# A state-space layer with a quantized MLP on 8 cores: diagonal matrices of B read from a DRAM image drawn by two-byte transfers, in place of VectorE products

**Trace summary.** The page is one execution under the profiler, slowest core; times in us unless marked ns, Lnnn a source line. Parts: engine busy times, 40 slices in busy tenths (PEclk is TensorE's granted clock), DMA queues, the critical chain, the costliest instruction groups (busy, mean ns, idle before and its releaser), DMA issues. The chain is left out here.

```text
span 3097.7 us, 64736 instructions; the slowest of 8 cores (3061.5 to 3097.7 us)
## 1 busy us (share of the span) xinstructions
PE 2050.4 (66%) x24030; PEld 1368.1 (44%) x24030; DVE 2617.3 (84%) x2662; ACT 2289.1 (74%) x3135; POOL 1799.9 (58%) x1553
## 2 busy tenths in 40 slices
PE   1223389997899735666666666574676766777776
PEld 0122255554444424555555555562444433444443
DVE  6988767665888789988998998997999999999984
ACT  6978855554555547899899889895888886877771
POOL 6989822111444363334434534505999998999993
PEclk9999999999999856686676676666989897888878
DMA  5768644446433200100100000005210113221212
GB/s 203 239 194 258 213 147 150 137 135 227 161 124 118 108 31 19 37 20 19 37 19 20 28 29 20 19 2 88 86 35 23 34 34 72 68 71 53 67 43 107
DMA packets 113883, 270.83 MB, mean 87 GB/s; under 512 B 35008, under 2 KB 39392, under 8 KB 111520
## 3 DMA queue, kind: packets, MB, share of 16 engines
q1 hardware_dynamic: 100832, 221.77, 22.7%
q0 software_dynamic: 12736, 44.83, 4.7%
HBM read 185.82 MB, written 80.74 MB: 86 GB/s over the span
## 5 line engine op out<-in xcount | busy, mean ns | idle before, releaser
L1656 DVE TENSOR_TENSOR_SCAN s_hb<-s_ab,h_sb,s_psu 128x768 f32<-128x768 f32 (+1 forms) x512 | 819.1, 1660 | 67.1 <-PE s_psu L1442 49.5
L1227 DVE SCALAR_TENSOR_TENSOR pf_E<-pf_E,pf_psu 128x1344 f32<-128x1344 f32 x512 | 776.6, 1551 | 90.2 <-ACT pf_E L1170 43.2
L1697 POOL TENSOR_TENSOR s_hcb<-s_hb,s_Crep 128x768 bf16<-128x768 f32 (+1 forms) x512 | 766.2, 1526 | 50.8 <-DVE s_hb L1656 46.6
L1170 ACT ACTIVATE pf_E<-pf_D,A_sb 128x1344 f32<-128x1344 f32 x512 | 705.1, 1425 | 92.3 <-DVE pf_E L1227 88.7
L1110 PE MATMUL pf_psu<-pf_Bd,pf_dxT 128*128 128x64 bf16 x10752 | 545.3, 220 | 286.8 <-DVE pf_E L1227 282.6
L1110 PEld LDWEIGHTS pf_psu<-pf_Bd,pf_dxT 128*128 128x128 bf16 x10752 | 488.0, 116 | 364.3 <-issue 362.7
L1617 ACT ACTIVATE s_ab<-s_dt,A_sb 128x768 f32<-128x768 f32 (+1 forms) x512 | 439.2, 871 | 47.9 <-DVE s_hb L1656 46.3
L1442 PE MATMUL s_psu<-s_Bd,s_dxT 128*128 128x64 bf16 x5632 | 282.8, 204 | 198.2 <-DVE s_hb L1656 190.4
L1180 POOL TENSOR_SCALAR pf_dt<-pf_dt 128x512 f32<-128x512 f32 x96 | 127.2, 1325 | 469.9 <-ACT pf_dt L1135 468.4
L1442 PEld LDWEIGHTS s_psu<-s_Bd,s_dxT 128*128 128x128 bf16 x5632 | 242.2, 105 | 342.7 <-issue 328.1
L1452 PE MATMUL s_psy<-s_hcb,eye_sb 128*128 128x512 bf16 (+2 forms) x1024 | 271.6, 358 | 18.6 <-POOL s_hcb L1697 18.1
(11 more groups left out here) (149 smaller groups left out, 3939.0 us busy)
## 6 DMA issues: line engine op xcount, KB each, us to landing
w_xl<-x_pre SPq DMA_DIRECT2D x42, 512.0 KB, 5.4
sxc<-c_xc SPq DMA_DIRECT2D x48, 448.0 KB, 2.5
pf_xct<-sxc SPq DMA_DIRECT2D x16, 1344.0 KB, 6.7
w_x<-wg SPq DMA_DIRECT2D x22, 512.0 KB, 4.6
w_xl<-x_own SPq DMA_DIRECT2D x22, 512.0 KB, 5.0
w_x<-wu SPq DMA_DIRECT2D x22, 512.0 KB, 3.9
w_x<-wdn SPq DMA_DIRECT2D x16, 512.0 KB, 4.8
f_wl<-inwT POOLq DMA_DIRECT2D x16, 512.0 KB, 5.0
```

Source lines behind the costliest of these rows:

```text
L1170: act.activation(out=Eb[k % 4][:], in_=Db[et % 2][:, t0:t0 + CW], func=AF.Exp, scale=A_sb[:, col:col + 1])._wait_ge(b_cs.sem, et + 1).then ...
L1227: v.scalar_tensor_tensor(Eb[k % 4][:], Eb[k % 4][:], 1.0, ps_u[k % 2][:, 0:CW], ALU.mult, ALU.mult, accum_out=acc[:, col, c:c + 1])._wait_ ...
L1656: v.tensor_tensor_scan(hb[k % 4][:, 0:width(w)], ab[k % 4][:, 0:width(w)], ps_u[k % 2][:, 0:width(w)], h0_sb[:, col:col + 1], ALU.mult, AL ...
L1697: pool.tensor_tensor(hcb[k % 4][:, 0:wd], hb[k % 4][:, 0:wd], Crep[:, n, 0:wd], ALU.mult)._wait_ge(s_h.sem, k + 1).then_inc(s_hc.up())
```

**Starting point.**

| | us |
|---|---|
| three executions | 3112.69, 3096.98, 3188.98 (median 3112.69) |
| span of the profiled execution, slowest core (7) | 3097.7 |
| spans of the odd cores 1, 3, 5, 7 | 3081.9, 3076.5, 3083.5, 3097.7 |
| spans of the even cores 0, 2, 4, 6 | 3061.5, 3064.1, 3065.5, 3063.7 |
| busy: VectorE, ScalarE, TensorE, GpSimd | 2617.3 (84%), 2289.1 (74%), 2050.4 (66%), 1799.9 (58%) |

**Reference program.**

```python
xn = _layernorm(x, axis=-1)
x = x + attn(xn, ...) + ffn(xn, ...)          # ffn: fp4 quantized linear layers

# attn, with E = 2048 channels, 16 states (NS), L = 4096 tokens
x = _rmsnorm(resid, norm_w)
skip = x @ skip_w.T
x = silu(_causal_depthwise_conv(x @ in_w.T, conv_w, conv_b))
A = -jnp.exp(A_log)
delta = softplus(x @ wd1.T @ wd2.T + wd2_b)
Bm = x @ wb.T
Cm = x @ wc.T
def step(h, inp):
    xt, dt, bt, ct = inp
    A_bar = jnp.exp(dt[..., None] * A)
    h = A_bar * h + (dt * xt)[..., None] * bt[:, None, :]
    return (h, jnp.einsum('ben,bn->be', h, ct))
y = (scan(step) + x * W_D) * silu(skip)
return resid + y @ out_w.T
```

**Patch.** A DRAM tensor `sBd` is added: 64 rows (token within a block of 64) of 16 x 4096 bf16 values, with one value of padding in the diagonal view, so that a step along that view moves one row down and one column on. At the start of the projection GpSimd sets a zero tile and issues one transfer that fills the rows with zeros. Each group of the projection then has ScalarE issue 16 transfers (one for each state), which copy B from `sB` onto the diagonals, one two-byte value at a time; ScalarE waits for the group's stores of B and C first. The prefix and scan stages load the blocks from `sBd`, twice (once for each half of the partitions), in four parts of four states each. The transposes of B, their eviction and all VectorE products that made `Bd` are gone, as is the function `diagonals`, and `Bd` is laid out with the state outside the block.

```diff
@@ -110,6 +110,10 @@
     sskw = di("sskw", [ET, 128, D], BF16)
     sow = di("sow", [ET, 128, D], BF16)
     sB = di("sB", [NS, L], BF16)
+    sBd = di("sBd", [64 * (NS * L + 1)], BF16)
+    Bd_rows = sBd[0:64 * NS * L].rearrange("(t n a k) -> t n a k", n=NS, k=64, a=L // 64)
+    Bd_diag = sBd.rearrange("(t r) -> t r", r=NS * L + 1)[:, 0:NS * L].rearrange(
+        "t (n a k) -> t n a k", n=NS, k=64)
     sC = di("sC", [NS, L], BF16)
 
     sbp = lambda n, s, dt=F32: nc.alloc_sbuf_tensor(n, s, dt)
...
+        zero = sb("c3_zero", [64, L], BF16)
         ps_x = [ps(f"c3_psx{j}", [128, 2 * CH]) for j in range(3)]
         ps_a = ps("c3_psa", [DTR + 2 * NS, 2 * CH])
         c_x = Sem(nc, "c_pe_x")
...
+        st_z = Sem(nc, "c_st_zero")
+        st_d = [Sem(nc, f"c_st_diag{g}") for g in range(NG)]
+        c_z = Sem(nc, "c_pool_zero")
...
-                for n in range(NU + 3):
+                def diagonals(act, g):
+                    a0, na = groups[g][3] // 64, groups[g][2] * 2
+                    if g == 0:
+                        act.wait_ge(st_z.sem, 16)
+                    act.wait_ge(st_b.sem, 32 * (g + 1))
+                    with nc.allow_non_contiguous_dma(reason="diagonals of B"):
+                        for n in range(NS):
+                            act.dma_start(out=Bd_diag[:, n, a0:a0 + na, 0],
+                                          in_=sB[n, a0 * 64:(a0 + na) * 64].rearrange("(a t) -> t a", t=64)).then_inc(st_d[g].up(16), 16)
+
...
@@ -934,6 +952,8 @@
                         silu(act, n - 1)
                     if n >= ET + 2 and (n - 2) % ET == 0:
                         take(act, (n - 2) // ET - 1)
+                    if n >= ET + 4 and (n - 4) % ET == 0:
+                        diagonals(act, (n - 4) // ET - 1)
 
             @blk.vector
             def _(v):
@@ -967,6 +987,12 @@
                     pool.wait_ge(c_cr.sem, 5 * n + 4)
                     pool.tensor_tensor(c[:, 0:1], c[:, 0:1], tap[:, 2:3], ALU.add).then_inc(c_cr.up())
 
+                NA = (groups[-1][3] + groups[-1][2] * 128) // 64
+                pool.memset(zero[:], 0.0).then_inc(c_z.up())
+                pool.wait_ge(c_z.sem, 1)
+                pool.dma_start(out=Bd_rows[:, :, 0:NA, :].rearrange("t n a k -> t n (a k)"),
+                               in_=zero[:, 0:NA * 64].unsqueeze(1).broadcast_to((64, NS, NA * 64))).then_inc(
+                                   st_z.up(16), 16)
                 carry(pool, 0)
                 carry(pool, 1)
                 for n in range(NU):
...
         NCK = -(-T // 1536)
         CW = T // NCK
@@ -1021,7 +1012,7 @@
         pieces = [(t0, min(CH, T - t0)) for t0 in range(0, T, CH)]
         P = len(pieces)
         EX = P + 1
-        Bd = sb("pf_Bd", [128, NB, NS, 64], BF16)
+        Bd = sb("pf_Bd", [128, NS, NB, 64], BF16)
         dtile = sb("pf_dt", [128, T])
         xct = sb("pf_xct", [128, T])
         hl = sb("pf_hl", [128, NB, 2, 64], BF16)
...
-                d_sync(sp)
+                def load_diagonals(sp, c, q):
+                    a0, a1 = c * CW // 64, (c + 1) * CW // 64
+                    if q == 0:
+                        for first, last, d in drawn:
+                            if first < a1 * 64 and last > a0 * 64:
+                                sp.wait_ge(d.sem, 16 * NS)
+                    for r in range(2):
+                        sp.dma_start(out=Bd[64 * r:64 * r + 64, 4 * q:4 * q + 4, a0:a1, :].rearrange(
+                            "p n a k -> p n (a k)"), in_=Bd_rows[:, 4 * q:4 * q + 4, a0:a1, :].rearrange(
+                                "p n a k -> p n (a k)")).then_inc((b_be if c else b_bd[q]).up(16), 16)
+
                 for et in range(ET):
                     if et > 0:
                         sp.wait_ge(b_dx.sem, 3 * et)
                     sp.dma_start(out=xct[:], in_=sxc[et * 128:(et + 1) * 128, 0:T]).then_inc(
                         b_ld.up(16), 16)
+                    if et == 0:
+                        for c in range(NCK):
+                            for q in range(4):
+                                load_diagonals(sp, c, q)
 
             @blk.tensor
             def _(pe):
@@ -1101,22 +1103,23 @@
                     t0 = c * CW
                     if k >= 2:
                         pe.wait_ge(b_s.sem, k - 1)
-                    if et == 0 and n == 0:
-                        pe.wait_ge(b_bd.sem, (t0 + CW) // 64)
+                    if et == 0:
+                        if c == 0:
+                            pe.wait_ge(b_bd[n // 4].sem, 32)
+                        elif n == 0:
+                            pe.wait_ge(b_be.sem, 128)
                     if g == 0:
                         pe.wait_ge(b_Te.sem, P * (et + 1))
                     for b in range(CW // 64):
                         tb = t0 // 64 + b
                         mi = pe.matmul(ps_u[k % 2][:, b * 64:(b + 1) * 64], dxT[et % 2][:, tb, :],
-                                       Bd[:, tb, n, :], start=True, stop=True)
+                                       Bd[:, n, tb, :], start=True, stop=True)
                     mi.then_inc(b_u.up())
 
-                d_tensor(pe, ps_u[1][:].bitcast(BF16))
                 for i in range(P):
                     low_delta(pe, 0, i)
                 for i in range(P):
                     turned(pe, 0, i)
-                pe.wait_ge(d_bt.sem, 1)
                 for et in range(ET):
                     for g in range(G):
                         if et + 1 < ET and g in z_at:
...
-                def diagonal(v, tb):
-                    v.tensor_tensor(Bd[:, tb, :, :], eye2.unsqueeze(1).broadcast_to((128, NS, 64)),
-                                    bt[:, tb, :].unsqueeze(-1).broadcast_to((128, NS, 64)),
-                                    ALU.mult).then_inc(b_bd.up())
-
                 v.memset(onescol, 1.0).then_inc(b_k.up())
                 v.memset(zero1[:], 0.0).then_inc(b_k.up())
-                v.wait_ge(b_k.sem, 2)
-                d_vector(v)
-                B1 = CW // 64
                 for j in range(2):
                     v.memset(Db[j][:, T - 1:T], 0.0).then_inc(b_k.up())
-                for tb in range(B1):
-                    diagonal(v, tb)
                 v.wait_ge(b_k.sem, 4)
                 sum_delta(v, 0)
                 for et in range(ET):
@@ -1220,9 +1212,6 @@
                             sum_delta(v, et + 1)
                         k, (n, c) = et * G + g, step(et, g)
                         col = et * NS + n
-                        if et == 0 and g < NS - 2:
-                            for tb in range(B1 + g * (NB - B1) // (NS - 2), B1 + (g + 1) * (NB - B1) // (NS - 2)):
-                                diagonal(v, tb)
                         v.wait_ge(b_u.sem, k + 1)
                         v.scalar_tensor_tensor(Eb[k % 4][:], Eb[k % 4][:], 1.0, ps_u[k % 2][:, 0:CW],
                                                ALU.mult, ALU.mult,
...
 
+                def load_diagonals(sp, w, q):
+                    a0, na = tokens(w).start // 64, width(w) // 64
+                    if q == 0:
+                        for g0, g1, d in drawn:
+                            if g0 < (a0 + na) * 64 and g1 > a0 * 64:
+                                sp.wait_ge(d.sem, 16 * NS)
+                    for r in range(2):
+                        sp.dma_start(out=Bd[64 * r:64 * r + 64, 4 * q:4 * q + 4, 0:na, :].rearrange(
+                            "p n a k -> p n (a k)"), in_=Bd_rows[:, 4 * q:4 * q + 4, a0:a0 + na, :].rearrange(
+                                "p n a k -> p n (a k)")).then_inc(s_bd[q].up(16), 16)
+
                 def store_y(sp, w):
                     t0, nt = chunks[w // ET][0] // 128, width(w) // 128
                     sp.wait_ge(s_ym.sem, w + 1)
...
 
-                d_sync(sp)
                 load_x(sp, 0)
                 for q in range(4):
+                    load_diagonals(sp, 0, q)
...
                         for q in range(4):
+                            sp.wait_ge(s_u.sem, NS * w + 4 * (q + 1))
+                            load_diagonals(sp, w + 1, q)
                             sp.wait_ge(s_hc.sem, NS * w + 4 * (q + 1))
                             load_C(sp, w + 1, q)
                 store_y(sp, U - 1)
@@ -1435,12 +1433,12 @@
...
-                        pe.wait_ge(s_bd.sem, w // ET * NS + n + 1)
+                        pe.wait_ge(s_bd[n // 4].sem, 32 * (w // ET + 1 + (first > 0)))
                     if k >= 2:
                         pe.wait_ge(s_h.sem, k - 1)
                     for tb in range(width(w) // 64):
                         mi = pe.matmul(ps_u[k % 2][:, tb * 64:(tb + 1) * 64], dxT[w % 2][:, tb, :],
-                                       Bd[:, tb, n, :], start=True, stop=True)
+                                       Bd[:, n, tb, :], start=True, stop=True)
                     mi.then_inc(s_u.up())
...
             def _(v):
-                def diagonal(v, c, n):
```

(35 more changed lines are left out.)

**Estimate beforehand.** The odd cores, which end last, were taken to decide, with VectorE the busiest engine. 31 us gained in the prefix stage, nothing net in the scan stage, about 25 lost in the projection: hardly any change, 3100 us, range 3050 to 3290.

**Outcome.** Change in run time: +4.1%.

| | before | after |
|---|---|---|
| device time, median us | 3105.4 | 3234.11 |
| ratio, 95% interval | | 1.0408 (1.0377 to 1.044) |
| spans of odd cores 1, 3, 5, 7 | 3081.9, 3076.5, 3083.5, 3097.7 | 3201.4, 3235.0, 3196.0, 3213.2 |
| spans of even cores 0, 2, 4, 6 | 3061.5, 3064.1, 3065.5, 3063.7 | 3146.3, 3147.0, 3154.3, 3147.7 |

The account below looks back on a forecast made before the run.

Parts of the forecast that it names:

- the projection's term: Projection: zero fill and memset cost about 10 us, ScalarE's waits for the store of B 15 us; about 25 us lost.
- The price of a two-byte transfer: Projection: at half of 0.11 us per packet, 65,536 transfers fill all 16 engines for 230 us, about the projection's length.
- The way to the other side: Two-byte transfers cost 0.11 us, 457 us in all; ScalarE is held or prefix stage waits: 3250 us; slower by over 2% 0.38.
- Prefix stage: About 31 us gained: 8.29 us wait for transposed B at its start, 23 us of products between sums.
- Scan stage: Net nothing: 3 us back at its start, some 14 us between chunks, against about 20 us for loading 3.1 MB of diagonals.

**Why the prediction was wrong.**

It forecast 3100 us (3050 to 3290) and hardly any change; measured were 3234 us and a ratio of 1.0408. The time lies inside the wide range, but the forecast of no change failed.

- **Main cause.** ScalarE stands still while it issues bursts of 16 two-byte transfers. On the slowest core the five bursts took 130.8 us, four of them in the middle of the projection, where TensorE, VectorE and GpSimd soon wait for ScalarE, and the last one (37.1 us) at the end, where the next stage waits for it. Without the transfers the kernel took 3093.2 us instead of 3234.1; with the same transfers, one in each unit of the projection (one channel tile of one group), 3140.9 us from ScalarE and 3136.2 us from SyncE.
- **The step that failed: the projection's term.** The prediction gave the projection a loss of 25 us: 10 us for the zero fill and 15 us in which ScalarE waits for the stores of B. The time for which ScalarE is held while it issues was put at nothing in this sum. Measured on the odd cores, the projection grew by 154 us (mean). On the slowest core it was 166.7 us, from 292.6 to 459.3: 130.8 us of issuing, 12.6 us of waits ahead of the four bursts in the middle (15 us forecast), 18 us for the zero fill (10 us forecast), and 5 us left over. The zero fill's part showed as waits for the convolution's stores, which land late while the fill is in flight: 20.5 us in the kernel without the drawing.
- **The price of a two-byte transfer.** The prediction took half of the mean 0.11 us per packet, 230 us of all 16 engines. The engines' records show 1.1% of 16 engines for 66,816 packets, 8.5 ns each and 36 us of all 16 together, 6 times less. In a stretch of the first burst the engines were 29% busy, in one of the last 15%. So the mean over this kernel's packets said nothing on the two-byte ones, and the engines' busy share does not show what holds the issuer.
- **The way to the other side.** The prediction named it, ScalarE held while it issues, at 3250 us. The kind of wait was right; the reason given, DMA engines filled for 457 us, was not, and no term of a sum leads to the 3250 us, so that they lie near the measured time is luck.
- **Prefix stage.** The forecast was a gain of 31 us. 23.6 us came, by the means of the odd cores: 5.5 us at its start (8 us forecast) and 18 us between the sums, where 23 us of products went but VectorE's other waits before sums grew by 3 us (74.3 to 77.2 us; for TensorE 0.3 us before each of the sums 2 to 5 on the slowest core). The last 2 us are not explained.
- **Scan stage.** The forecast of nothing, net, held: by the means of the odd cores the first scan came 9 us sooner after the prefix stage's end (3 us forecast), and the wait for the tokens of the skip path grew by 14 us (9.0 to 23.2; 20 us forecast). Over the stage 31 us of products went, and VectorE's waits for TensorE before the scans grew by 34 us (42.4 to 76.4). From the stage's start to the last VectorE instruction 2.6 us were gained in the mean, but the cores scatter from 17 us gained to 14 us lost, so the near zero is in part chance.
- **Two parts of the drawing's cost.** With contiguous runs in place of single values, the same 80 issues on ScalarE gave 3164.9 us: about 72 us above no issues at all, and 69 us below the changed kernel. So roughly half of the drawing's price is the bare number of issues in a row with the waits ahead of them, and half is the backlog that single values build up.
- **What is left with the issues spread.** Issued by SyncE one per unit, the drawing still cost 43 us (3136.2 against 3093.2 us). VectorE's idle time at the end of the projection grew from 6.8 to 44.6 us, which is the whole 37.7 us by which this stage was longer: the last group's transfers have no work left to hide behind.

What stays open: where the backlog stands, since the engines are 15 to 29% busy in it; and why the last burst took 37.1 us on core 3 and 21.0 us on core 5. The even cores' first bursts (30 to 40 us) stand at 1205 to 1246 us of their own spans, beside the odd cores' last ones at 1196 to 1243 us; whether they hinder each other was not tried. What the lower clock behind a burst costs (0.83 in the 24 us after the first one, 0.93 before it) was not separated, nor was the tail removed in a run.

The Trainium skill, "DMA: Bandwidth & Descriptors", Rules for kernel authors, says that a strided last dimension becomes one descriptor per element. The trace agrees: 66,816 packets are 65,536 values and 16 for each of the 80 issues. The Trainium skill, same page, Anatomy of one DMA, which is about transfers issued by GpSimd, calls the cost of descriptor generation small and says "You can emit a lot of descriptors before the incremental cost shows up". The issues here come from ScalarE and SyncE: a spaced one would fit that sentence, with 0.54 us for up to 896 values; 16 in a row would not, with 19 to 37 us.

**What to carry to other kernels.**

Price a DMA by three clocks: the engines' time, the time to land, and the time for which the issuing engine stands still. A queue that is issued on a compute engine puts the last of these into that engine's program; put one issue between two pieces of its work, or issue from an engine without work, and keep bursts out of the end of a stage, where all others wait for it. Work taken from the busiest engine at a stage's start is worth only what it opens, here 5.5 us for 24 us of products.

**What was not expected of the hardware.**

- A two-byte transfer DRAM to DRAM kept a DMA engine 8.5 ns by the records, but 16 transfers of 896 values each, back to back, held the issuer for 22 to 27 us on the slowest core, 1.6 to 1.9 ns per value.
- One issue held the issuer for 0.54 us (single values, with some 3 us between issues) or 0.6 us (16 contiguous runs, back to back), so 16 of the latter took 9.9 us. The spaced ones took no longer though the transfer before had not landed (4.6 us to landing, median, for 896 values).
- Transfers of two bytes, spaced out and issued by SyncE, made the projection 37.7 us longer, all of it idle time at its end, and nothing before. One 8192 KB fill from GpSimd cost it 18 us; waits for stores that landed late came to 20.5 us with it.
- Bursts of 16 such transfers (640 to 896 values each) took between 17.2 and 37.1 us on the odd cores of one execution, up to 40.0 us on an even one, and up to 43 us in the kernel with the drawing added alone. Their length does not follow the number of values: the 37.1 us were for 768 each.
- With TensorE idle in the last burst its granted clock was 0.50, the lower of its two levels, against 0.93 in the projection just before the first burst.
